# Two transformer blocks on one core: the MLP up-projections from upper and lower parts, for two batches at once, and another order of the first loads and tables

## The chip, the cores and the metric

The kernel runs on one core of one Trainium2 chip. The core has a tensor engine (PE; its weight loads, PEld, are listed apart), a vector engine (DVE), a scalar engine (ACT), POOL (GpSimd) and SP (SyncE), which here only issues DMAs. The metric is the device time of one launch in microseconds (us). Before the change three runs took 3546.16, 3546.41 and 3547.53 us, so the median is 3546.41 us.

## The reference

The input x is 64 batches of 128 rows of 128 values; each batch has one conditioning vector of 128 values and a context of 120 rows of 96. All is fp32. Two blocks follow each other, each of self-attention, cross-attention and an MLP, and each of these adds its result to x:

```python
# block 0, per batch; ada_ln normalizes rows, then scales and shifts them by t @ W + b
x = attn(ada_ln(x, t, n1_w, n1_b), itself, q1, k1, v1, o1_w, o1_b) + x
x = attn(ada_ln(x, t, n2_w, n2_b), context, q2, k2, v2, o2_w, o2_b) + x
a, gate = split(ada_ln(x, t, n3_w, n3_b) @ ff_w1 + ff_b1)      # 128 -> 2 x 512
x = (a * gelu(gate)) @ ff_w2 + ff_b2 + x                       # 512 -> 128
# block 1: rotary self-attention, rotary cross-attention on a normalized context, and
x = gelu(adaln(x) @ ff_w1 + ff_b1) @ ff_w2 + ff_b2 + x         # 128 -> 512 -> 128
```

An attention has 16 heads of 64; its q, k and v weights are 128 (or 96) by 1024.

## The kernel before, in words

Six stages run one after the other over the 64 batches: 0 self-attention, 1 cross-attention, 2 the gated MLP, 3 rotary self-attention, 4 rotary cross-attention, 5 the plain MLP. x stays in SBUF (`x_all`) all the time. The order of work on each engine is written out by hand: every engine has its own program of stage functions, and semaphores that count batches join them. A stage is a loop of steps, one for each batch (`over`: two steps unrolled, then a hardware loop of four steps a turn, then the last six unrolled); an attention stage that is followed by an MLP has three more (`run_out`).

In a step of an MLP (function `mlp` of each engine) DVE centres a later batch (`layer_norm`, L813), PE transposes it (`turn`, L1077), ACT scales and shifts it into `hT` (`modulate`, L550), and PE multiplies it with the up weights `w1` (`up`, L1306: eight blocks of 128 columns in the gated MLP, four in the plain one, each an fp32 product of 128 x 128 x 128, which the trace shows as two instructions). ACT applies Gelu and the bias (L705). In the gated MLP DVE multiplies the other half with it (`gated`, L1032). PE multiplies down (`down`, L1314: four blocks, eight instructions), POOL has added the bias to x beforehand (`add_bias`, L400), DVE adds the product to x (`add_product`, L827), takes the row statistics (`statistics`, L762, L766, L771), and POOL raises the variance to the power -1/2 (L389). `hT`, the banks of `up` and `hidT` are used in turn by even and odd batches; one bank serves all turns.

The projections to q, k and v are done in another way (`product`, L1084 to L1086): weights and input are split into an upper part, rounded to the type fp32r, and a lower part, the rest; three fp32r products (upper x upper, upper x lower, lower x upper) are added in PSUM. Q and K are projected for two batches at once, 256 columns wide (`project_qk`). ACT writes the upper part of the input (L552), POOL the lower (`input_lower`, L417). The weights are split by ACT (`part_hi`, L537) and DVE (`part_lo`, L794 and L797), for stage 0 ahead of everything and for each later attention in three steps near the end of the stage before it (`parts_at`, `PART_STEPS`: steps 58, 59 and 60; for stages 1, 3 and 4 that is in stages 0, 1 and 2). Raw weights wait in the buffers `rot_mul`, which a rotary stage uses itself.

A rotary step's DVE program is in this order: the reciprocal of the row sums of the batch before (`inverse`, L844), the addition to x and the statistics, the row maxima (L837) and rotary products (L878), a copy, and one rotary sum (`sums`, L888). POOL normalizes the probabilities (L412) when a reciprocal is there.

At the start SP issues all loads from its one queue: eight batches of x, q, k, v, the conditioning, seven weights of the scale and shift tables, eleven bias columns, the first output weights, the rest of x, the context and so on. PE waits for all of the tables' loads (`N_COND`), makes all tables' products (L1068, L1070), waits until DVE has made all five tables (`ada_tables`), and then turns four batches and projects q and k of the first two. The first scores (L1115) follow.

## Time and profile before

| | |
|---|---|
| median of three runs | 3546.41 us (3546.16 to 3547.53) |
| profiled execution | 3546.39 us, its span 3544.3 us |
| PE busy | 3469.9 us, 98% |
| DVE busy | 2839.0 us, 80% |
| ACT busy | 2787.0 us, 79% |
| POOL busy | 2028.7 us, 57% |
| MLP of block 0, first up-projection to last addition | 1593.3 to 1775.7 us |
| MLP of block 1, the same | 3412.2 to 3541.9 us |

Busy times of different engines overlap. Matmuls are pipelined, so a record of one is longer than the distance to the next; where it matters, distances between starts are taken. In the timeline a line gives the start, the time from there to the end of the group, the engine, the line of the kernel, the operation, the tiles and the count, and in brackets the idle time of the engine before it and what ended it.

### The profile page before, as it was taken

To read this page: it belongs to the slowest core of one execution; us is meant where nothing else is said; L and a number is where in the kernel's file an instruction comes from. 1 tells how busy PE (TensorE), PEld (TensorE's weight loads), DVE (VectorE), ACT (ScalarE), POOL (GpSimd) and SP (SyncE) were. 2 spreads that over 40 slices of the span, in tenths; PEclk is the share of its full clock that TensorE was granted. 3 is DMA by queue.
4 is the path that set the end of the run, shared out by engine and by line. 5 is a ranking of instruction groups with operands and counts; after the bars stand their busy time and mean duration, and the time that the engine had idled before them with its cause. 6 is when DMAs were issued, how large, how long until landed. Compare 5 with 4: busy or idle time off the path is not lost. (4 is left out here: it accounts for less than half of the span.)

```text
span 3544.3 us, 119687 instructions
## 1 busy us (share of the span) xinstructions
PE 3469.9 (98%) x39445; PEld 3194.6 (90%) x39445; DVE 2839.0 (80%) x7006; ACT 2787.0 (79%) x11281; POOL 2028.7 (57%) x2121
## 2 busy tenths in 40 slices
PE   7999999999999999999989999999999999999999
PEld 6999999999999999989978889898888888888889
DVE  6777777786666666677889999999999999999942
ACT  5878878888888888875568888888888888888877
POOL 3444444444444444443367777777777777777732
PEclk9999999999999999999999999999999999999999
DMA  6000000000000000000000000000000000000001
GB/s 145 0 0 0 0 0 0 0 18 2 0 0 0 0 0 0 0 24 0 11 9 0 0 0 0 0 0 0 1 2 0 0 0 0 0 0 0 1 15 34
DMA packets 33096, 23.16 MB, mean 7 GB/s; under 512 B 13087, under 2 KB 29535, under 8 KB 32991
## 3 DMA queue, kind: packets, MB, share of 16 engines
q1 hardware_dynamic: 32991, 21.81, 2.5%
q8 instruction: 60, 0.98, 0.1%
q14 instruction: 45, 0.37, 0.0%
HBM read 17.61 MB, written 4.19 MB: 6 GB/s over the span
## 5 line engine op out<-in xcount | busy, mean ns | idle before, releaser
L587 ACT ACTIVATE probs<-bank,neg_max 128x128 f32<-128x128 f32 (+1 forms) x4096 | 1438.3, 379 | 112.6 <-DVE neg_max L837 106.6
L412 POOL TENSOR_TENSOR probs<-probs,inv_sum 128x1024 f32<-128x1024 f32 (+1 forms) x512 | 943.4, 1843 | 766.6 <-DVE inv_sum L844 766.6
L587 ACT ACTIVATION_READ_ACCUMULATOR probs<-bank,neg_max 128x1 f32 x4096 | 912.9, 223 | 0.0
L837 DVE TENSOR_REDUCE neg_max<-bank 128x4 f32<-128x512 f32 (+1 forms) x1024 | 654.0, 659 | 31.0 <-PE bank L1129 17.3
L878 DVE TENSOR_TENSOR rot_mul<-bank,turns 128x512 f32<-128x512 f32 (+1 forms) x1024 | 644.8, 670 | 3.9 <-PE bank L1086 3.4
L596 ACT ACTIVATE probsT<-bank 120x512 f32<-120x512 f32 (+1 forms) x640 | 372.5, 609 | 279.1 <-PE bank L1139 278.9
L1139 PE MATMUL bank<-ident,probs 128*128 128x128 f32 (+1 forms) x4096 | 586.4, 276 | 3.9 <-POOL probs L412 1.6
L430 POOL TENSOR_TENSOR qT<-rot_mul 128x512 f32<-128x512 f32 x256 | 329.3, 1286 | 406.7 <-DVE rot_mul L878 406.7
L1152 PE MATMUL bank<-probsT,v 128*64 128x128 f32 (+1 forms) x8192 | 504.1, 276 | 4.6 <-ACT probsT L596 4.1
L1162 PEld LDWEIGHTS bank<-w_o,oT 128*128 128x128 f32 x4096 | 487.0, 192 | 20.8 <-DVE oT L859 2.9
L1162 PE MATMUL bank<-w_o,oT 128*128 128x128 f32 x4096 | 499.5, 275 | 1.8 <-DVE oT L859 0.9
L1139 PEld LDWEIGHTS bank<-ident,probs 128*128 128x128 f32 (+1 forms) x4096 | 455.7, 139 | 35.7 <-ACT kT L569 1.9
L1152 PEld LDWEIGHTS bank<-probsT,v 128*64 128x64 f32 (+1 forms) x8192 | 442.0, 137 | 41.0 <-ACT probsT L596 5.1
L851 DVE COPY probsT<-bank 128x512 f32<-128x512 f32 (+1 forms) x384 | 262.6, 684 | 87.7 <-PE bank L1139 87.7
L1084 PE MATMUL bank<-h_hi,w_q_hi 128*128 128x256 f32 x1024 | 320.6, 313 | 10.9 <-DVE rot_mul L878 6.9
L577 ACT ACTIVATE v<-bank 128x512 f32<-128x512 f32 (+1 forms) x512 | 320.5, 626 | 0.0
L389 POOL TENSOR_TENSOR rstd<-mean_var,minus_half 128x1 f32 (+1 forms) x384 | 208.4, 548 | 148.1 <-DVE mean_var L771 148.0
L1086 PE MATMUL bank<-h_hi,w_q_lo 128*128 128x256 f32 x1024 | 289.4, 283 | 0.0
L1085 PE MATMUL bank<-h_lo,w_q_hi 128*128 128x256 f32 x1024 | 287.9, 281 | 0.0
L1129 PE MATMUL bank<-kT,qT 32*128 32x128 f32 (+1 forms) x8192 | 266.2, 277 | 20.0 <-issue 8.2
L1129 PEld LDWEIGHTS bank<-kT,qT 32*128 32x128 f32 x8192 | 242.6, 188 | 45.8 <-issue 45.8
L844 DVE RECIPROCAL inv_sum<-row_sum 128x8 f32<-128x8 f32 x512 | 99.9, 195 | 223.6 <-ACT probs L587 223.6
(112 smaller groups left out, 7256.8 us busy)
## 6 DMA issues: line engine op xcount, KB each, us to landing
out<-x_all SPq DMA_DIRECT2D x64, 64.0 KB, 1.5
ctx_all<-in_ctx SPq DMA_DIRECT2D x1, 2880.0 KB, 35.1
rot_mul<-in_L_xcond_q SPq DMA_DIRECT2D x2, 512.0 KB, 6.1
w_o<-in_L_xcond_o_w SPq DMA_DIRECT2D x2, 512.0 KB, 13.2
rot_mul<-in_L_xcond_sa_wkv SPq DMA_DIRECT2D x2, 512.0 KB, 4.2
w<-in_L_xcond_ff_w SPq DMA_DIRECT2D x3, 256.0 KB, 4.4
rot_mul<-in_L_xcond_ca_wkv SPq DMA_DIRECT2D x2, 384.0 KB, 4.5
x_all<-in_x SPq DMA_DIRECT2D x1, 512.0 KB, 4.0
```

Source lines behind the costliest of these rows:

```text
L412: pool.tensor_tensor(pg, pg, r, ALU.mult).then_inc(p_ready, 1)
L430: pool.tensor_tensor((qT if i < 2 else kT)[:, tile:tile + 2, slot:slot + 2, 0:n], mul[:, :, 0, :, :], mul[:, :, 1, :, :], ALU.add).then_in ...
L577: act.activation(v[0:nk, par, BANK * half:BANK * (half + 1)], bank[src_bank][0:nk, :], ACT.Copy).then_inc(v_copied[half], 1)
L587: last = act.activation(probs[:, c_, k, 0:nk], bank[c_][:, k * nk:(k + 1) * nk], ACT.Exp, bias=neg_max[:, par, h:h + 1], accum_out=row_sum ...
L596: act.activation(probsT[0:nk, c_, :, :], bank[flex(st, par, f"T{c_}")][0:nk, :].rearrange("p (h n) -> p h n", h=HC), ACT.Copy).then_inc(pt ...
L837: dve.tensor_reduce(neg_max[:, par, HC * c_:HC * c_ + HC], bank[c_][:, 0:HC * st["nk"]].rearrange("p (h j) -> p h j", h=HC), AX_X, ALU.max ...
L878: last = dve.tensor_tensor(rot_mul[i % 2][:, u, :, :, 0:n], src, turns[:, 1 - u:3 - u, 0:n].unsqueeze(2).to_broadcast([P, 2, 2, n]), ALU.mult)
L1084: pe.matmul(dst, left["hi"], right["hi"], start=True, stop=False)
L1129: last = pe.matmul(bank[r][:, k * nk:(k + 1) * nk], qT[rows, 2 * k + e, slot, :], kT[rows, 2 * k + e, slot, 0:nk], start=(e == 0), stop=(e ...
L1139: last = pe.transpose(bank[flex(st, par, f"T{c_}")][0:nk, k * N:(k + 1) * N], probs[:, c_, k, 0:nk], ident[:, :])
L1152: last = pe.matmul(bank[flex(st, par, f"O{half}")][r * DH:(r + 1) * DH, k * N:(k + 1) * N], v[0:nk, 1 - par, h * DH:(h + 1) * DH], probsT[ ...
L1162: last = pe.matmul(bank[flex(st, par, "OUT")][:, 0:D], oT[:, k, :], st["wo"][:, k, :], start=(k == 0), stop=(k == QT - 1))
```

## The change

1. The MLPs' `up` multiplies two batches at once, 256 columns, from upper and lower parts of weights and input. A step does half of the column blocks of a pair. `modulate` writes upper parts in the MLPs too, and POOL the lower ones. Gelu and `gated` work on two batches, 256 columns an operation, two operations a step. Turns use two banks in turn and run one batch further ahead.
2. The up weights are split at the end of the last step of the attention before (`ff_part_hi`, `ff_part_lo`); the parts lie in the place of that stage's q weights. So the parts of stage 4's weights are made in steps 58 to 60 of stage 3, at the end of the step, and the raw weights wait in the place of the up weights.
3. At the start the table of stage 0 is made alone ahead of the turns; the other tables' products stand between the turns and the first projection, and DVE makes those tables at the end of step 0. ACT's queue loads q and k. PE does twelve transposes of the identity first and two after the first table's products. Two batches instead of four are turned before the first projection; the lower part of v is POOL's.

```diff
+WARM = (12, 2)
+ATTEND_LAG = 1
...
+            return w1_place[:, :] if st["s"] == 4 else rot_raw[m]
...
+        FED_BANK = (4, 5, 0, 1)
+        TURN_BANK = (4, 7)
...
-            k = st["s"] + 1
-            if isinstance(b, int) and b in PART_STEPS and k < len(parted):
+            k = {0: 1, 1: 2, 3: 3}.get(st["s"])
+            if k and isinstance(b, int) and b in PART_STEPS:
...
+        def ff_parts_at(st, b):
+            return stages[st["s"] + 1] if isinstance(b, int) and b == NB - 1 and st["s"] in (1, 4) else None
...
# SP
-                sp.dma_start(x[:, 0:few, :], x_in[:, 0:few, :]).then_inc(ld_x0, DMA_INC)
-                load_raw(0)
+                load("L0_xcond_n1_b", ld_n1_b)
                 sp.dma_start(cond[:, :], t["cond_1024"]).then_inc(ld_cond, DMA_INC)
-                for n in ADA + tuple(ada_cols):
-                    load(n, ld_cond)
+                sp.dma_start(x[:, 0:2, :], x_in[:, 0:2, :]).then_inc(ld_x0, DMA_INC)
+                load(ADA[0], ld_n1)
+                sp.dma_start(x[:, 2:few, :], x_in[:, 2:few, :]).then_inc(ld_x4, DMA_INC)
+                for n in ADA[1:]:
+                    load(n, ld_ada)
+                for m in "v":
+                    src = parted[0]["raw"][m]
+                    sp.dma_start(raw_w(parted[0], m)[0:src.shape[0], :], src).then_inc(ld_raw[m], DMA_INC)
+                for n in ada_cols:
+                    load(n, ld_cols)
...
+                    if s == 2:
+                        sp.wait_ge(ada_done, 4)
...
                 load_late(3)
+                load_late(4)
                 load_raw(3)
-                load_late(4)
+                sp.wait_ge(lo_done, 12)
                 load_late(5)
# POOL, mlp
                 def step(b, slot):
-                    add_bias(st, b)
+                    if off(st, b, 3):
+                        input_lower(*off(st, b, 3), (slot + 3) % SLOTS)
+                    if off(st, b, 0):
+                        add_bias(st, b)
                     if off(st, b, -2):
                         new_inv_std(*off(st, b, -2))
# ACT
+            def ff_part_hi(mst, st):
+                cols = mst["w1"].shape[1]
+                act.wait_ge(ld_w[mst["s"]], DMA_INC * len(load_order[mst["s"]]))
+                act.wait_ge(qk_ready, (st["kfirst"] + NB) * QK)
+                act.activation(w_part[mst["place"]]["q", "hi"][:, 0:cols], mst["w1"][:, :], ACT.Copy).then_inc(f_hi_done, 1)
...
+                        for m in "qk":
+                            act.dma_start(raw_w(st, m), st["raw"][m]).then_inc(ld_raw[m], DMA_INC)
+                        for i, m in enumerate("qk"):
                             part_hi(st, m, i)
+                        act.wait_ge(n1_done, 1)
+                    for b in range(2):
                         modulate(st, b, b, 4 + b)
...
+                        for i in range(QK):
+                            copy_qk(st, st, 0, 0, 0, i, 4 + i)
+                    for b in range(2, SLOTS):
+                        modulate(st, b, b, FED_BANK[b])
...
+                    for k in range(2):
+                        i = 2 * half + k
+                        col = FT + i if st["gated"] else i
+                        last = act.activation((gate if st["gated"] else hidT)[:, i, slot:slot + 2, :],
+                                              bank[half][:, 2 * N * k:2 * N * (k + 1)].rearrange("p (s n) -> p s n", s=2),
+                                              ACT.Gelu, bias=st["b1"][:, col:col + 1])
                     last.then_inc(gelu_done, 1)
# DVE
+            def ff_part_lo(mst):
+                cols = mst["w1"].shape[1]
+                dve.wait_ge(f_hi_done, 1 if mst["gated"] else 2)
+                hi, lo = (w_part[mst["place"]]["q", part][:, 0:cols] for part in ("hi", "lo"))
+                dve.tensor_tensor(lo, mst["w1"][:, :], hi.bitcast(F32), ALU.subtract).then_inc(f_lo_done, 1)
...
+                    if st["s"] == 0 and isinstance(b, int) and b == 0:
+                        other_tables()
...
                     products(*now, 3)
                     sums(*now, 3)
+                    weights(*now)
...
                 def step(b, slot):
+                    if off(st, b, 4):
+                        layer_norm(*off(st, b, 4), slot % 2)
+                    half = slot % 2
+                    if st["gated"] and off(st, b, 0):
+                        gated(b - half, slot - half, half)
                     if off(st, b, -2):
+                        add_product(*off(st, b, -2), 5 + slot % 2)
                         result_statistics(*off(st, b, -2))
# PE
+            for _ in range(WARM[0]):
+                pe.transpose(bank[7][:, 0:P], ident[:, :], ident[:, :])
+            pe.wait_ge(ld_cond, DMA_INC)
             pe.transpose(bank[0][:, 0:NB], cond[:, :], ident[0:NB, 0:NB]).then_inc(condT_ready, 1)
...
+            def other_products():
+                pe.wait_ge(ld_ada, DMA_INC * (len(ADA) - 1))
+                w = [ada_w[n][:, a * D:(a + 1) * D] for n in ADA[1:3] for a in range(2)] + [ada_w[n] for n in ADA[3:]]
+                for k, left in enumerate(w):
+                    last = pe.matmul(bank[3][:, k * NB:(k + 1) * NB], left, condT[:, :], start=True, stop=True)
+                last.then_inc(ada_ready, 1)
...
+                    for b in range(2):
+                        turn(st, b, b, FED_BANK[b])
+                    if st["s"] == 0:
+                        other_products()
...
+                def up(b, slot, half):
+                    right = {part: h_part[part][:, slot:slot + 2, :].rearrange("d s n -> d (s n)") for part in ("hi", "lo")}
+                    if not half:
+                        pe.wait_ge(parts_ready, b + (first + 2))
+                    for lin in range(1 + st["gated"]):
+                        wait(pe, hid_ready if lin else gelu_done, b + (kfirst - 1 + half))
+                        for k in range(2):
+                            col = ((FT if st["gated"] and not lin else 0) + 2 * half + k) * P
+                            left = {part: w_part[st["place"]]["q", part][:, col:col + P] for part in ("hi", "lo")}
+                            last = product(bank[2 * lin + half][:, 2 * N * k:2 * N * (k + 1)], left, right)
+                        last.then_inc(f_lin_ready if lin else f_gate_ready, 1)
...
                 def step(b, slot):
+                    half = slot % 2
+                    if off(st, b, 0):
+                        up(b - half, slot - half, half)
+                    if off(st, b, -2):
+                        down(b - 2, (slot + 2) % SLOTS)
+                    if off(st, b, 3):
                         pe.wait_ge(h_ready, b + (first + 2))
+                        turn(*off(st, b, 3), 1 - slot % 2, TURN_BANK[1 - slot % 2])
```

## Rows read from the trace of the kernel before

**Rows 1.** Stretches: length, busy us (instructions) by engine, granted clock, DMA share, GB/s.
```profile
17.00:20.00 3.00, 2.67 (x13) 2.48 (x12) 0.22 (x2) 0.00 (x0) 0.00 (x0) 1.00 0.94 287
1699.00:1750.00 51.00, 51.00 (x460) 51.00 (x459) 40.10 (x200) 28.76 (x93) 17.84 (x37) 1.00 0.00 0
3425.00:3520.00 95.00, 95.00 (x811) 92.66 (x810) 30.29 (x95) 70.68 (x238) 21.84 (x48) 1.00 0.11 32
```
**Rows 2.** Timeline, one step of the gated MLP: start, us, engine, line, operation.
```profile
1702.47 1.13 DVE L1032 SCALAR_TENSOR_TENSOR kT<-bank,b_L_xcond_ff_b,qT 128x128 f32<-128x128 f32 x4 [0.31 <-ACT qT L705]
1702.86 1.95 PE L1306 MATMUL bank<-hT,w 128*128 128x128 f32 x16
...
1704.64 0.27 PE L1077 MATMUL bank<-ident,xn 128*128 128x128 f32 x1
...
1704.74 0.16 DVE L771 TENSOR_TENSOR mean_var<-mean_var_new,zero_eps 128x2 f32 x1
1704.75 1.06 PE L1314 MATMUL bank<-w,kT 128*128 128x128 f32 x8
...
1705.26 1.12 DVE L1032 SCALAR_TENSOR_TENSOR kT<-bank,b_L_xcond_ff_b,qT 128x128 f32<-128x128 f32 x4 [0.35 <-ACT qT L705]
...
1705.65 1.95 PE L1306 MATMUL bank<-hT,w 128*128 128x128 f32 x16
```
**Rows 3.** Timeline of the plain MLP, two up-projections 48 steps apart.
```profile
3425.15 1.06 PE L1306 MATMUL bank<-hT,w 128*128 128x128 f32 x8
...
3521.07 1.06 PE L1306 MATMUL bank<-hT,w 128*128 128x128 f32 x8
```
**Rows 4.** Timeline, PE: two projections, fourteen of the same form between them.
```profile
31.28 0.28 PE L1084 MATMUL bank<-h_hi,w_q_hi 128*128 128x256 f32 x1
...
33.05 0.28 PE L1084 MATMUL bank<-h_hi,w_k_hi 128*128 128x256 f32 x1
```
**Rows 5.** Timeline of the start.
```profile
6.05 1.06 ACT L537 ACTIVATE w_q_hi<-rot_mul 128x1024 fp32r<-128x1024 f32 x1 [4.02 <-DMA rot_mul<-in_L_xcond_q]
...
15.14 2.82 PE L1068 MATMUL bank<-probs 128*128 128x64 f32 x12 [0.31 <-ACT probs L613]
...
23.51 0.46 ACT L550 ACTIVATE hT<-bank,shift_tab,scale_tab 128x128 f32<-128x128 f32 x1 [8.43 <-PE bank L1077]
...
24.21 0.46 ACT L550 ACTIVATE hT<-bank,shift_tab,scale_tab 128x128 f32<-128x128 f32 x1
24.46 0.45 POOL L417 TENSOR_TENSOR h_lo<-hT,h_hi 128x128 fp32r<-128x128 f32 x1 [15.32 <-ACT h_hi L552]
...
26.55 0.58 PE L1084 MATMUL bank<-h_hi,w_q_hi 128*128 128x256 f32 x1 [1.86 <-ACT h_hi L552]
...
35.32 2.06 PE L1115 MATMUL bank<-kT,qT 64*128 64x128 f32 x32 [1.04 <-DVE kT L867]
```
**Rows 6.** Timeline: the gated MLP's first up-projection and last addition.
```profile
1593.34 3.14 PE L1306 MATMUL bank<-hT,w 128*128 128x128 f32 x16
...
1775.66 0.29 DVE L827 TENSOR_TENSOR x_all<-bank,x_all 128x128 f32<-128x128 f32 x1 [0.31 <-PE bank L1314]
```
**Rows 7.** Timeline: a weight split in the gated MLP, and a rotary step's turn.
```profile
1762.43 1.06 ACT L537 ACTIVATE w_v_hi<-rot_mul 96x1024 fp32r<-96x1024 f32 x1 [1.18 <-DMA rot_mul<-in_L_xcond_ca_wkv]
...
1763.74 1.21 DVE L797 TENSOR_TENSOR w_v_lo<-rot_mul,w_v_hi 96x1024 fp32r<-96x1024 f32 x1
...
2206.78 0.19 DVE L844 RECIPROCAL inv_sum<-row_sum 128x8 f32<-128x8 f32 x1
...
2207.14 1.90 POOL L412 TENSOR_TENSOR probs<-probs,inv_sum 128x1024 f32<-128x1024 f32 x1
...
2207.82 1.23 DVE L771 TENSOR_TENSOR mean_var<-mean_var_new,zero_eps 128x2 f32 x1
```
**Rows 8.** Timeline: the last step of the second rotary stage.
```profile
3400.50 0.20 DVE L844 RECIPROCAL inv_sum<-row_sum 128x8 f32<-128x8 f32 x1 [2.16 <-ACT probs L587]
```

More of the change, by code:

```diff
@@ L412, in normalize, with lo_of_values @@
                 pool.tensor_tensor(pg, pg, r, ALU.mult).then_inc(p_ready, 1)
+            def lo_of_values():
+                rows = stages[0]["raw"]["v"].shape[0]
+                pool.wait_ge(hi_done, 3)
+                pool.wait_ge(lo_done, 2)
+                hi, lo = (w_part[stages[0]["place"]]["v", part][0:rows, :] for part in ("hi", "lo"))
+                pool.tensor_tensor(lo, raw_w(stages[0], "v")[0:rows, :], hi.bitcast(F32), ALU.subtract).then_inc(lo_done, 1)
             def input_lower(st, b, slot):
@@ L444, in attention @@
                                 rotated(st, st, e, e % 2, e - e % 2, i)
+                            if not e:
+                                for b in range(2, SLOTS):
+                                    input_lower(st, b, b)
                     if st["fore"]:
                         input_lower(st, SLOTS, 0)
+                pool.wait_ge(ld_w[st["s"]], DMA_INC * len(load_order[st["s"]]))
                 def bias(st, b, slot):
@@ L694, in mlp, with gelu @@
                 first, kfirst = st["first"], st["kfirst"]
-                def gelu(b, par):
-                    act.wait_ge(f_gate_ready, b + (kfirst + 1))
-                    col = FT if st["gated"] else 0
+                def gelu(b, slot, half):
+                    act.wait_ge(f_gate_ready, b + (kfirst + 1 + half))
                     if st["gated"]:
-                        wait(act, hid_ready, b + (kfirst - 1))
+                        wait(act, hid_ready, b + (kfirst - 1 + half))
                     else:
-                        wait(act, w_ready, b + (first - 1))
-                    for i in range(FT):
-                        dst = (gate if st["gated"] else hidT)[:, i, par, :]
-                        last = act.activation(dst, bank[par][:, i * N:(i + 1) * N], ACT.Gelu,
-                                              bias=st["b1"][:, col + i:col + i + 1])
+                        wait(act, w_ready, b + (first - 2))
+                    for k in range(2):
[4 more added lines that the diff above has]
+                                              ACT.Gelu, bias=st["b1"][:, col:col + 1])
@@ L1016, in rotary_step @@
                     sums(*now, 3)
+                    weights(*now)
                 over(dve, rotary_step if st["rot"] else plain_step)
@@ L1022, in mlp, with gated @@
                 first, kfirst = st["first"], st["kfirst"]
[L1024 to L1033 removed]
+                def gated(b, slot, half):
+                    dve.wait_ge(f_lin_ready, b + (kfirst + 1 + half))
+                    dve.wait_ge(gelu_done, b + (kfirst + 1 + half))
+                    wait(dve, w_ready, b + (first - 2))
+                    for k in range(2):
+                        i = 2 * half + k
+                        last = dve.scalar_tensor_tensor(
+                            hidT[:, i, slot:slot + 2, :].rearrange("p s n -> p (s n)"),
+                            bank[2 + half][:, 2 * N * k:2 * N * (k + 1)], st["b1"][:, i:i + 1],
+                            gate[:, i, slot:slot + 2, :].rearrange("p s n -> p (s n)"), ALU.add, ALU.mult)
@@ L1179, in attention @@
                                 pe.wait_ge(qk_copied[i], st["kfirst"] + e)
+                            if st["s"] == 0 and (e, i) == (0, 2):
+                                pe.wait_ge(lo_done, 2)
                             project_qk(st, e % 2, e - e % 2, i, 4 + i)
+                        if e == 0:
+                            for b in range(2, SLOTS):
+                                turn(st, b, b % 2, FED_BANK[b])
+                    pe.wait_ge(h_ready, st["first"] + SLOTS)
+                    if st["s"] == 0:
+                        pe.wait_ge(ada_copied, 1)
+                        pe.wait_ge(lo_done, 3)
                     if st["fore"]:
```

255 lines of the change are left out of this document (126 added, 129 removed).

## The prediction

> **What bounds the kernel now.** I read the page's spans first: one execution of 3544.3 us, 3546.39 us in all, so 2.1 us lie around the span; the median of the three runs is 3546.41 us, so a sum on the profiled time stands for the median. Then the table of stretches. In the gated MLP (1699 to 1750) the tensor engine (PE) is busy 51.00 of 51.00 us beside 40.10 for the vector engine (DVE), 28.76 for the scalar engine (ACT) and 17.84 for POOL; in the plain MLP (3425 to 3520) PE has 95.00 of 95.00 and ACT 70.68 [rows 1]. Busy records overlap, so the timeline decides: in the gated MLP one step lies between two first up-projections, 1702.86 and 1705.65, 2.79 us, and PE fills it: sixteen instructions of L1306 until the turn at 1704.64 (1.78 us, 0.111 each), the turn 0.11, eight of L1314 in 0.90 [rows 2]. DVE's own work in that step is 1705.26 - 1702.47 less the 0.35 in which it waits for ACT, 2.44 us. So PE is the bound there, and only shorter PE work shortens a step. In the plain MLP 48 steps take 3521.07 - 3425.15 = 95.92 us, 2.00 each, where seventeen PE instructions at 0.111 need 1.89: PE, with 0.1 of stall [rows 3]. Third, the timeline of the start: PE's first projection is at 26.55 and the first scores at 35.32, after all tables [rows 5]; from there PE has work without a break, so what the start gains stays gained.
>
> **The change, part by part.**
>
> *Up-projection.* Now each 128-column block and batch is an fp32 product, two instructions of 0.111 us. After, a block serves two batches with three fp32r products of 256 columns, the form of the Q/K projections, which follow one another at full clock every (33.05 - 31.28)/15 = 0.118 us [rows 4]. A gated step (half of a pair's blocks) has 12: 1.42 instead of 1.78. PE's step becomes 1.42 + 0.11 + 0.90 = 2.43, but 0.36 shorter; 64 steps give 23.0. Will DVE follow? Its gated product goes from four operations of 128 columns (1.12 us together [rows 2]) to two of 256. No row has this shape; below, the two cost half (0.56, if width is free), above the same 1.12 (if only columns count). I take 0.85, the middle, so that DVE needs 2.2 a step, with 1.9 and 2.44 as ends; at the upper end DVE, not PE, sets the step, 0.01 longer.
>
> The plain step becomes 6 x 0.118 + 0.11 + 0.90 = 1.72 on PE. But a chain is longer than before: a turned batch now needs two ACT operations and a subtraction on POOL ahead of the up-projection. From ACT's start to POOL's start is 24.46 - 23.51 = 0.95, POOL's own 0.45 [rows 5]; with 0.3 for the turn and about 0.2 for signals (estimated from the gaps between such rows) 1.9 us from the turn's start. For the second batch of a pair PE has one step in hand, 0.11 + 1.72 = 1.83. So some 0.07 is lost per pair; bounds are 0 and, if the latency is wholly unhidden once a pair, 0.5 a step. I take 1.75 a step: 0.25 x 64 = 16.0.
>
> *The MLPs' ends.* The gated MLP runs now from 1593.34 to its last addition at 1775.66 [rows 6]: 182.32, or 3.7 above 64 x 2.79. Part is the slow start: the first sixteen take 3.14 instead of 1.78. Part is the next attention's weight splitting in its last steps, which leaves. After, the first up-projection waits for a second batch and the subtraction: 0.70 (24.21 - 23.51) + 0.45 + 0.15 = 1.3 later. From 1594.64: two steps of up-projection alone, 2.84 + 0.22, and 2.0 for the low clock; 62 steps of 2.43 less three turns, 150.3; two last down-projections with a wait for the last gated half, 2.3. Sum 157.7, end 1752.3: 23.4 gained. Bounds 18 (nothing of the removed splitting shows, 0.08 a step lost) and 26. The plain MLP has the same longer ramp and nothing removed: 16.0 - 2.0 = 14.0; bounds 7 and 18.
>
> *The start.* Now PE waits for every column load before the first transpose, makes all tables (twelve products in 2.82, so 0.235 each, in fact twenty), and then turns. After, only the first table stands ahead of the turns; sixteen other product instructions stand between turns and projection and wait for six loads. The first 1 MB (x and q) is in at 6.05, and the engines move 287 GB/s [rows 1, 5]; 2.2 MB must be in for those products, since q, k, two pieces of x, conditioning and seven tables come first or beside: 6.05 + 1.2 MB/287 = 10.2. The products: 16 x 0.235 = 3.8, 14.0. Two passes of 24 projections at 0.118 are 5.7, the turns of batches 2 and 3 0.25, copies at the end (ACT now makes all four of the first pass and two more modulations between) 1.0: scores at 21.0 instead of 35.32, 14.3 gained. Lower bound: the 8.77 us from first projection to scores stay (22.8) and the products wait 1.5 longer: 11.0. Upper: products at 0.111 and loads at 8.5: 17.5. That the clock is still low for the products is assumed; the warming transposes may lift it.
>
> On the two queues, the row says that at 17 to 20 us the DMA engines are 94% busy at 287 GB/s with one queue [rows 1]. The Trainium skill (DMA: Bandwidth & Descriptors, "Issuing engines are not separate DMA queues") says that DMAs started by different engines run on the same 16 DMA engines and only issue time is saved. By that rule the loads end at 10.2 as above; if q and k cost the other queue nothing, they would end near 7, and the start would gain 17.
>
> *Put back on DVE.* The remaining tables are fourteen small DVE operations at the end of attention step 0; DVE waits for ACT there now, so I take 0.5 of their cost; bounds 0 and 3.
>
> *Weight splitting moved.* Stage 4's q, k and v parts go from the gated MLP's tail into the last steps of the first rotary stage, at the end of a step: ACT 1.06 and DVE 1.21 in a row [rows 7]. Queued behind on DVE are the reciprocal of the next step's chain (2206.78), and POOL's normalisation (2207.14) waits for it; the reciprocal would come some 2.2 us later, because ACT is free only about then. In that stage PE and DVE are both nearly full, so I take 1.8 for each of three: 5.5. Bounds 1 (slack swallows it) and 9 (DVE's operation runs beside POOL's). The plain MLP's own split sits the same way at the end of the last step before it: ACT 0.5, DVE 0.65, ahead of the reciprocal that starts at 3400.50 as soon as ACT is done [rows 8]; 1.7 late. The gated MLP's split lies where DVE waits for ACT: 0.5; bounds of these two together 0 and 4.
>
> Other edits (the banks' order, the late loads' order, waits moved behind the fill) I cost at nothing: their transfers have hundreds of us, and the second rotary fill's earlier start is eaten by POOL's two subtractions in it. Uncovered, they could cost 1.
>
> Sum on 3546.39: -23.4 - 14.0 - 14.3 + 0.5 + 5.5 + 1.7 + 0.5 = -43.5, so **3503 us**.
>
> **Rivals.**
> A. The chain in the plain MLP, not PE, sets its step: a wait takes the place of the work removed. For: the chain of 1.9 against 1.83 in hand, and the 0.1 stall that is there now. Against: two turn banks instead of one. At 1.95 a step the gain there falls from 14.0 to 1.2: 3516 us.
> B. The start gains nothing beyond the tables, because the first attention's fill or its output weights bind: scores at 31 instead of 21. For: PE waits for them ahead of its loop, and on SP's queue they stand behind twenty other loads. Against: x's rest and the context, which fill the engines until after 30 us, stand behind them. 3513 us.
> C. Slower. In the rotary stage the tiny DVE operation on two SBUF tensors starts at 2207.82 and takes 1.23, to 2209.05, where POOL's normalisation, from 2207.14 for 1.90, ends at 2209.04; in the MLP the same operation takes 0.16 [rows 2, 7]. So POOL can hold DVE up. The change gives POOL a 0.45 subtraction in each MLP step. If it and the bias addition and the power (about 0.45 to 0.55 each) each held DVE's centring and statistics up in full, DVE's step would be 2.2 + 1.4 = 3.6: 0.8 x 64 = 52 lost instead of 23.4 gained: 3578 us. Slower overall from a DVE step of about 3.1 us on. Against: today bias and power cost the MLP step nothing visible. The Trainium skill (GPSIMD Engine Reference, "1. Specifications") has the rule behind it: POOL's SBUF interfaces are shared with the vector engine and contend with its two-port modes or two SBUF inputs; the rotary rows agree.
> D. The up-projection doesn't run at 0.118 in the MLP (at 0.149 nothing is won per gated step): both MLPs gain little, 3535 us. For: nothing in the rows; the same shapes run at 0.118 for 3 us on end.
>
> **How the numbers follow.** Forecast 0.62, A 0.14, B 0.12, C 0.04, D 0.05, 0.03 for something unnamed. The forecast's own bounds, not all at one end at once, give 3490 to 3514; A and B's neighbourhood adds little above, so the range is 3489 to 3517. What can be told from no change is 0.2%, 7 us. Forecast, A, B and D lie beyond it on the fast side; C on the slow side, and a strong D or the unnamed may be no change: 0.93, 0.03, 0.04.
>
> **What would show it.** In the profile after: L1306's successor in 256-column groups 0.118 apart; gated steps 2.43 apart, plain ones near 1.75; first scores near 21; three steps at the end of the first rotary stage about 1.8 longer; DVE's two gated operations below 1.12 together. Wrong if gated steps are DVE's, not PE's, or if PE waits in each pair of the plain MLP for POOL's subtraction.

## The result and the profile after

The changed kernel takes 3523.47 us (median; 3522.60 to 3524.19) against 3546.97 us of the kernel before in the same session: ratio 0.9933, 95% interval [0.9916, 0.9950]. That is 23.5 us gained where 43.5 were forecast, outside the range of 3489 to 3517. The profiled execution has a span of 3521.8 us against 3544.3, 22.5 less.

Reading the same four points in both traces gives a balance:

| piece | forecast | measured | read at |
| --- | --- | --- | --- |
| start | -14.3, +0.5 | -12.1 | first scores at 23.26 instead of 35.32 |
| gated MLP with both ends | -23.4, +0.5 | -11.4 | first rotary scores at 1771.28 instead of 1794.70, less 12.1 |
| rotary stages, splitting moved in | +5.5 | +6.0 | last batch's rotary scores at 3372.34 instead of 3389.77 |
| end of the last rotary step, plain MLP | +1.7, -14.0 | -5.1 | rest of the span |

A piece is the reading of one execution. Eight kernels of the experiments begin with the same program as the changed one; their first scores stand between 23.05 and 24.55, so the start's gain is 10.8 to 12.3, and a difference of about 1 us in one piece says little.

The two MLPs hold nearly all of the miss. First, the same two stretches as in [rows 1] (length, busy us and instructions by engine, granted clock, DMA share, GB/s), in the changed kernel:

```profile
1610.00:1730.00 120.00, 114.69 (x952) 110.65 (x951) 88.06 (x406) 69.24 (x180) 65.06 (x135) 1.00 0.00 0
3420.00:3500.00 80.00, 79.43 (x656) 75.20 (x655) 27.81 (x88) 69.37 (x175) 38.41 (x88) 1.00 0.12 36
```

PE, which filled the gated stretch before, is now idle for 5.3 of 120 us, and DVE is busy for only 88: by shares nothing is full. The timeline of the gated MLP, four steps of PE and of DVE (start, us, engine, line, operation, idle before it and what the profile thinks ended that):

```profile
1660.97 0.27 PE L1178 MATMUL bank<-ident,xn 128*128 128x128 f32 x1
...
1663.62 0.27 PE L1178 MATMUL bank<-ident,xn 128*128 128x128 f32 x1
...
1664.30 0.35 DVE L890 TENSOR_SCALAR xn<-x_all,mean_var,rstd 128x128 f32 x1 [0.75 <-PE bank L1178]
...
1666.03 0.27 PE L1178 MATMUL bank<-ident,xn 128*128 128x128 f32 x1
...
1666.94 0.35 DVE L890 TENSOR_SCALAR xn<-x_all,mean_var,rstd 128x128 f32 x1 [0.46 <-issue]
...
1667.20 0.87 DVE L1125 SCALAR_TENSOR_TENSOR kT<-bank,b_L_xcond_ff_b,qT 128x256 f32<-128x256 f32 x2
...
1668.20 1.15 PE L1427 MATMUL bank<-w,kT 128*128 128x128 f32 x8 [0.48 <-DVE kT L1125]
...
1669.19 0.27 PE L1178 MATMUL bank<-ident,xn 128*128 128x128 f32 x1
...
1669.48 0.34 DVE L890 TENSOR_SCALAR xn<-x_all,mean_var,rstd 128x128 f32 x1 [0.35 <-PE bank L1178]
...
1671.62 0.27 PE L1178 MATMUL bank<-ident,xn 128*128 128x128 f32 x1
...
1672.01 0.35 DVE L890 TENSOR_SCALAR xn<-x_all,mean_var,rstd 128x128 f32 x1 [0.35 <-PE bank L1178]
```

The turns (L1178) close PE's steps: 2.65, 2.41, 3.16 and 2.43, together 10.65 us, so 2.66 a step. Two of four are what was forecast for all. In the long one the down-projection waits 0.48 for a gated product, which DVE starts at 1667.20 although its up-projection was through at about 1665.3: DVE is behind. DVE's own steps, from L890 to the next L890, come to 10.65 as well, and in them it is idle only ahead of L890, the centring: 0.75 + 0.46 + 0.35 + 0.35 = 1.91, or 0.48 a step; the 0.75 stands at each turn of the loop of four steps. The profile puts most of that down to PE's turn. But the centring at 1664.30 is of the step whose turn buffer was freed by the turn of 1660.97, long done; and twice the label is "issue", nothing at all. The forecast's 2.2 of work for DVE is right to 0.01 (8.74 over four steps); the gaps are what it left out.

The plain MLP, the same view:

```profile
3468.35 0.27 PE L1178 MATMUL bank<-ident,xn 128*128 128x128 f32 x1
...
3468.78 0.46 ACT L603 ACTIVATE hT<-bank,shift_tab,scale_tab 128x128 f32<-128x128 f32 x1 [0.19 <-PE bank L1178]
...
3469.67 0.46 POOL L449 TENSOR_TENSOR h_lo<-hT,h_hi 128x128 fp32r<-128x128 f32 x1 [1.03 <-ACT h_hi L604]
...
3470.06 0.27 PE L1178 MATMUL bank<-ident,xn 128*128 128x128 f32 x1
...
3470.26 0.38 PE L1185 MATMUL bank<-h_hi,w_q_hi 128*128 128x256 f32 x1
...
3471.95 0.27 PE L1178 MATMUL bank<-ident,xn 128*128 128x128 f32 x1
...
3473.66 0.27 PE L1178 MATMUL bank<-ident,xn 128*128 128x128 f32 x1
...
3475.69 0.27 PE L1178 MATMUL bank<-ident,xn 128*128 128x128 f32 x1
```

The chain from the turn at 3468.35 over ACT and POOL to the up-projection at 3470.26 is 1.91 long, in the next pair (3471.95 to 3473.98) 2.03; steps are 1.71, 1.89, 1.71, 2.03, on the mean 1.84 instead of 2.00 before [rows 3] and of the forecast 1.75.

The start, PE alone:

```profile
7.28 0.36 PE L1157 MATMUL bank<-ident,probs 64*128 64x64 f32 x1 [2.81 <-DMA probs<-in_cond]
...
10.94 3.68 PE L1172 MATMUL bank<-w 128*128 128x64 f32 x16 [0.34 <-DMA w<-in_L_xcond_b_w]
...
14.37 0.56 PE L1185 MATMUL bank<-h_hi,w_q_hi 128*128 128x256 f32 x1
...
17.08 0.41 PE L1185 MATMUL bank<-h_hi,w_k_hi 128*128 128x256 f32 x1
...
17.57 0.29 PE L1185 MATMUL bank<-h_hi,w_k_hi 128*128 128x256 f32 x1
...
23.26 2.06 PE L1216 MATMUL bank<-kT,qT 64*128 64x128 f32 x32 [1.41 <-DVE kT L944]
```

The weights of the other tables are in at 10.9 (forecast 10.2), the products end at 14.4 (14.0). Then twelve projections lie between 14.37 and 17.08, 0.22 apart, and in this execution only from about 17.3 on do they follow at the 0.118 that the forecast used throughout.

The end of the first rotary stage: POOL's power operation, one a step, and one split with what is queued behind it.

```profile
2497.50 0.55 POOL L413 TENSOR_TENSOR rstd<-mean_var,minus_half 128x1 f32<-128x1 f32 x1
...
2521.34 1.16 ACT L584 ACTIVATE w_k_hi<-w 96x1024 fp32r<-96x1024 f32 x1
...
2522.53 1.22 DVE L868 TENSOR_TENSOR w_k_lo<-w,w_k_hi 96x1024 fp32r<-96x1024 f32 x1 [1.72 <-ACT w_k_hi L584]
...
2523.68 0.19 DVE L921 RECIPROCAL inv_sum<-row_sum 128x8 f32<-128x8 f32 x1
...
2540.94 0.55 POOL L413 TENSOR_TENSOR rstd<-mean_var,minus_half 128x1 f32<-128x1 f32 x1
```

Three steps in 43.4 us where 37.4 is usual (12.3 and 12.6 in turn); the reciprocal waits behind DVE's half of the split, as foreseen.

### The profile page after: what moved, and what is told of

Its sections match the earlier page's. It is cut to its first block and busy times, and to the rows that moved or that the text cites. A ratio compares the mean times of both kernels' runs of the same rounds, so it can differ in the third digit from the quotient of the medians.

```text
span 3521.8 us, 118898 instructions
## 1 busy us (share of the span) xinstructions
PE 3447.1 (98%) x39075; PEld 3163.7 (90%) x39075; DVE 2825.7 (80%) x6878; ACT 2800.2 (80%) x11157; POOL 2088.2 (59%) x2250
## 5 line engine op out<-in xcount | busy, mean ns | idle before, releaser
L1185 PE MATMUL bank<-h_hi,w_q_hi 128*128 128x256 f32 x1408 | 440.8, 313 | 13.9 <-DVE rot_mul L955 8.2
L1187 PE MATMUL bank<-h_hi,w_q_lo 128*128 128x256 f32 x1408 | 398.7, 283 | 0.0
L1186 PE MATMUL bank<-h_lo,w_q_hi 128*128 128x256 f32 x1408 | 397.1, 282 | 0.0
L603 ACT ACTIVATE hT<-bank,shift_tab,scale_tab 128x128 f32<-128x128 f32 x384 | 181.9, 474 | 183.1 <-PE bank L1178 132.4
L1185 PEld LDWEIGHTS bank<-h_hi,w_q_hi 128*128 128x128 f32 x1408 | 268.1, 190 | 60.0 <-DVE rot_mul L955 47.1
L449 POOL TENSOR_TENSOR h_lo<-hT,h_hi 128x128 fp32r<-128x128 f32 x384 | 202.8, 528 | 172.4 <-ACT h_hi L604 116.2
## 6 DMA issues: line engine op xcount, KB each, us to landing
w_o<-in_L_xcond_o_w SPq DMA_DIRECT2D x2, 512.0 KB, 12.9
```

Of the source, the lines that this page charges most:

```text
L1185: pe.matmul(dst, left["hi"], right["hi"], start=True, stop=False)
L1186: pe.matmul(dst, left["hi"], right["lo"], start=False, stop=False)
L1187: return pe.matmul(dst, left["lo"], right["hi"], start=False, stop=True)
```

## Experiments

All times are medians of four runs; "below" and "above" are against the changed kernel's 3523.47. The kernel before came out at 3546.2 to 3546.9 in the three sessions. The four runs of one kernel lie 0.6 to 6.4 us apart (the changed kernel's 1.6), so a difference of medians under about 2 us shows nothing by itself; there the rows have to show it. Diffs are shortened.

**Is the gated MLP bound by DVE's gaps?** Three kernels. In the first, the centring's two waits on the stage before stand once ahead of the loop; the third, on the turn that frees its buffer, stays.

```diff
-                    dve.wait_ge(x_done, b + (first - NB + 1))
-                    dve.wait_ge(rstd_ready["new"], b + (first - NB + 1))
+                dve.wait_ge(x_done, st["first"])              # once, ahead of the loop
+                dve.wait_ge(rstd_ready["new"], st["first"])
```

> In both MLPs the two waits of the centring operation (L890) on earlier stages' counters stand once ahead of the loop instead of in every step; nothing else changes. Theory D: the gated MLP is bound by the vector engine's own order of work, 2.66 us a step (10.65 per four steps), of which 0.48 are gaps in which it waits for no other engine; fewer instructions ahead of L890 shorten the 0.35 gap to 0.15 to 0.25, a step to about 2.5, the whole by 6 to 10 us. Rival H: the tensor engine is held by the handshake of a pair (down-projection waits for the gated product of the step before), whatever the gap is; unchanged within 2 us.

Measured 3513.16, 10.3 below. The gap ahead of the centring (here L892) in its trace:

```profile
1653.20 0.35 DVE L892 TENSOR_SCALAR xn<-x_all,mean_var,rstd 128x128 f32 x1 [0.19 <-PE bank L1182]
...
1655.58 0.35 DVE L892 TENSOR_SCALAR xn<-x_all,mean_var,rstd 128x128 f32 x1 [0.19 <-issue]
```

0.35 has become 0.19, and at the loop's turn 0.75 has become 0.59. DVE's steps are three of 2.38 and one of 2.78, PE's turns three of 2.42 and one of 2.65, 2.48 on the mean for both. So DVE still sets the pace a little, although PE in the stretch 1610 to 1730 is busy for 120.00 of 120.00. The two waits never waited for anybody, as taking them out of the loop moved nothing but the gap; the instructions themselves were the 0.16.

In the second, on top of the first, DVE's operations are the same but woven, so that no operation of the statistics follows directly the one it reads; four more steps are unrolled on DVE and POOL:

```diff
+   layer_norm(b + 4); bn_stats(b - 3)
+   gated(b, 0); bn_aggr(b - 3); gated(b, 1); mean_var(b - 3); add_product(b - 2)
-   layer_norm(b + 4); gated(b); add_product(b - 2); bn_stats, bn_aggr, mean_var(b - 2)
```

> The same waits ahead of the loop, and in the gated MLP the vector engine's step is woven: the statistics of an addition are made one step later, each of their three operations behind one that it doesn't depend on. Same operations, same number. Theory D: the vector engine's step falls below the 2.43 us of the tensor engine, so steps are 2.43 apart and the whole is 13 to 15 us shorter. Rival H: the handshake stays, steps stay near 2.66, within 2 us of the changed kernel.

3512.02, 11.5 below: every step of the loop is 2.42, and DVE now waits for PE ahead of its gated product (21.7 us in 140). The gain is less than expected: only 56 of the changed kernel's 64 steps lie in the loop (the unrolled ones at its end were at 2.3 to 2.6 already), the first two steps are 0.9 longer, and in the profiled execution the start is 1.2 later (first scores at 24.44).

Third, PE is given less to do.

```diff
-                            last = product(bank[...], left, right)
+                            pe.matmul(dst, left["hi"], right["hi"], start=True, stop=False)
+                            last = pe.matmul(dst, left["lo"], right["hi"], start=False, stop=True)
```

> Leaves out one of the three products of each up-projection block (lower part of the input by upper part of the weights) in both MLPs; the lower part is still made and waited for. The tensor engine has 4 x 0.118 = 0.47 us less in a gated step, 0.24 less in a plain one. Theory D: gated steps stay at 2.66; in the plain MLP each pair is the chain of 1.91 and one step of the tensor engine, 1.71 - 0.24, so 0.12 a step; the whole 8 us shorter. If the tensor engine bounds both (H): gated steps fall by 0.47, the whole by 35 to 45 us.

3513.64, 9.8 below. The turns in its gated MLP:

```profile
1646.64 0.27 PE L1178 MATMUL bank<-ident,xn 128*128 128x128 f32 x1
...
1648.59 0.27 PE L1178 MATMUL bank<-ident,xn 128*128 128x128 f32 x1
...
1651.81 0.27 PE L1178 MATMUL bank<-ident,xn 128*128 128x128 f32 x1
...
1653.76 0.27 PE L1178 MATMUL bank<-ident,xn 128*128 128x128 f32 x1
...
1657.29 0.27 PE L1178 MATMUL bank<-ident,xn 128*128 128x128 f32 x1
```

1.95, 3.22, 1.95, 3.53: 10.65 for four, to the hundredth what it was, though PE has a fifth less to do (1.95 instead of 2.43). PE doesn't bound this loop. Of the 11.1 us by which the profiled execution is shorter, 6.4 lie behind the last rotary scores (the plain MLP, steps of 1.89, 1.48, 2.01, 1.48, as the chain theory has it), 2.8 between block 0's last attention scores and the first rotary ones, so at the gated MLP's ends, and 1.6 in the rotary stages.

**Is the plain MLP bound by the chain?**

```diff
+                        turn(*off(st, b, 3), ...)
                     if off(st, b, -2):
                         down(b - 2, (slot + 2) % SLOTS)
-                        turn(*off(st, b, 3), ...)
```

> In both MLPs the tensor engine turns the later batch ahead of the down-projection instead of behind it. Theory C: the plain MLP's step, 1.84 us on the mean of four (1.71, 2.03, 1.71, 1.90), holds 0.13 of waiting for the chain turn, two scalar operations, subtraction on POOL, 1.91 us long; turned 0.9 earlier it is covered, steps fall to 1.71 to 1.75, the whole by 6 to 8 us. The gated MLP doesn't move by theory D. Rival: the pauses come from the scalar engine's own step or from instruction issue; plain steps stay at 1.84.

3520.01, 3.5 below. The plain MLP's turns:

```profile
3442.63 0.27 PE L1178 MATMUL bank<-ident,xn 128*128 128x128 f32 x1
...
3444.34 0.27 PE L1178 MATMUL bank<-ident,xn 128*128 128x128 f32 x1
...
3446.05 0.27 PE L1178 MATMUL bank<-ident,xn 128*128 128x128 f32 x1
...
3447.78 0.28 PE L1178 MATMUL bank<-ident,xn 128*128 128x128 f32 x1
```

1.71 to 1.73 each: the pauses are gone, some 7 us over 56 steps. Of that 2.4 are lost in the gated MLP, where four steps now take 10.82 (2.43, 2.65, 2.47, 3.27) instead of 10.65. The order that suits one MLP is not the other's.

**What does the splitting cost in the rotary stage?** Once without DVE's half, once with the halves of k and v on POOL a step later.

```diff
-                        part_lo(*parts)                        # DVE, all three
+                        dve.memset(met_slot["new"][:, :], 0.0).then_inc(lo_done, 1)
```

> Leaves out the vector engine's half (the lower parts, 1.2 us each) of splitting the second rotary stage's three weights in steps 58 to 60 of the first rotary stage; the scalar engine's half stays. In the changed kernel these three steps take 14.6, 14.1 and 14.7 instead of 12.3 to 12.6, 5.3 us together. Theory S: the price is the two operations in a row, ahead of the reciprocal; without the second one 1 to 2 of the 5.3 stay, the whole falls by 3 to 4.3 us. Rival: the scalar engine's operation ahead of its copies (or the load into the staging place) sets the step alone; the whole falls by less than 1.

3521.59, 1.9 below. The steps fall to 13.4, 13.0 and 13.6, together 40.0 instead of 43.4, so DVE's half costs 3.4. The other 2.6 of the 6.0 above the usual steps are put down to ACT's half by subtraction only; the kernel before, which splits nothing there, has two steps of 13.2 and 13.0 too. The median moved by 1.9 only. By the points of the table, the rotary stages of the profiled execution are 4.2 shorter, and the start is 0.6, the gated MLP 0.9 and the end 1.2 longer, in places where the program is the same.

```diff
+                    if parts and parts[1] != "q":              # POOL, parts of the step before
+                        part_lo(*parts)
```

> The lower parts of the k and v weights of the second rotary stage are made by POOL a step later, in a gap of 1.66 us in which it waits for the vector engine, instead of by the vector engine; q stays. Theory S: these two steps lose most of their 2 us each; POOL's own operation (about 1.9) sticks out of its gap by 0.3 to 0.7: the whole falls by 2 to 3 us. Rival P: an operation of POOL holds the vector engine's small ones up, as its normalisation does in every rotary step, and nothing is gained, or 1 us lost.

3522.31, 1.2 below: four steps at 14.6, 12.5, 13.8 and 13.6 instead of 14.6, 14.1, 14.7 and 12.9, 1.8 less. POOL's two subtractions take 2.44 and 2.38, not 1.9, and stick out of the gap by that much more. Between the two theories, nearer to S.

**What does the split at the end of the last rotary step cost?**

```diff
-            ... b == NB - 1 and st["s"] in (1, 4)
+            ... b == {1: NB - 1, 4: NB}.get(st["s"])
```

> The plain MLP's weight is split in the run-out step behind the last rotary step (scalar engine: behind its first two copies of transposed probabilities; vector engine: behind the statistics), where both wait for PE, instead of ahead of the last reciprocal. Theory S: the reciprocal comes 1.5 to 1.7 us earlier (at 3383.1 instead of 3384.7), and the whole is 1.2 to 1.8 us shorter. Rival: the last rotary step's end is set by something else; within 0.5 us.

3521.96, 1.5 below; the last two reciprocals are 3.22 apart (3379.17 and 3382.39) instead of 4.84 (3379.86 and 3384.70): 1.6, against the 1.7 of the forecast.

**The start.** First no warming transposes, then thirty-three, the additional ones at the front, behind the conditioning's transpose and behind the first turns.

```diff
-WARM = (12, 2)
+WARM = (0, 0)
```

> Without the fourteen warming transposes. In the changed kernel the tensor engine's products and projections follow one another every 0.21 to 0.235 us until 17.3 us and every 0.118 from there. Theory N: the transposes end at 4.5, idle time follows, and they change nothing; first scores at 23.3, the whole within 1 us. Rival: they bring the fast pitch forward; without them it comes later than 17.3, first scores 1 to 3 us later.

```diff
-WARM = (12, 2)
+WARM = (24, 3, 2, 4)
```

> Thirty-three warming transposes in four places instead of fourteen in two, so that the tensor engine has next to no idle time from 1.6 us on. Theory W: the slow pitch lasts as long as it does because of the pauses between 4.5 and 8.5 us; without them the products and the first projections run at 0.118, 1.4 us are won in the projections and up to 1.5 in the products (if the loads, in at 10.9, allow): first scores at 20.5 to 22, the whole 1.5 to 3 us shorter. Rival: the fast pitch comes at 17.3 whatever was done before; first scores at 23.3 to 24.2.

Without: 3524.31, 0.8 above; projections run 0.21 apart until 19.4, first scores at 24.16. With thirty-three: 3521.90, 1.6 below. Its PE:

```profile
13.56 0.36 PE L1187 MATMUL bank<-h_hi,w_q_hi 128*128 128x256 f32 x1 [0.49 <-POOL h_lo L449]
...
15.06 0.28 PE L1187 MATMUL bank<-h_hi,w_k_hi 128*128 128x256 f32 x1
...
21.18 1.05 PE L1218 MATMUL bank<-kT,qT 64*128 64x128 f32 x14 [1.48 <-DVE kT L944]
```

Twelve projections take 1.50 instead of 2.71, and the scores come 2.1 earlier, before those of every execution with fourteen transposes. That is what theory W says. But it is one execution: the medians' ranges overlap (3520.39 to 3524.85 against 3522.60 to 3524.19), and the last kernel below has the same transposes and not the gain. Nor is theory N refuted: in the eight other kernels with the changed kernel's start the slow pitch ends anywhere between 16.6 and 20, and first scores stand at 23.05 to 24.55, so the 19.4 and 24.16 without transposes lie inside. That the fourteen transposes of the change help is not shown.

Then the two queues.

```diff
-                            act.dma_start(raw_w(st, m), st["raw"][m]).then_inc(ld_raw[m], DMA_INC)   # q, k
+                    sp.dma_start(raw_w(parted[0], m), parted[0]["raw"][m]).then_inc(ld_raw[m], DMA_INC)
```

> The first two weights (q, k) are loaded on SP's queue, behind the conditioning input, the first two batches and the first table's weights, instead of on the scalar engine's own. Theory R: both queues share the DMA engines, so what lies on the other queue (1 MB, in by 7.0 us) keeps the conditioning input, issued at 1.26, from landing before 7.2; on one queue it lands at 3 to 4.5, the first table comes earlier, the six other tables' weights still land at 10.5 to 11.5, and first scores stay within 22.5 to 24.5 us: the whole within 1.5 us. Rival: the second queue adds throughput; without it the tables' weights land 3 us later, first scores at 25.5 to 27, the whole 2 to 3.5 us longer.

```profile
4.39 0.35 PE L1157 MATMUL bank<-ident,probs 64*128 64x64 f32 x1
...
12.14 3.68 PE L1172 MATMUL bank<-w 128*128 128x64 f32 x16 [4.82 <-DMA w<-in_L_xcond_b_w]
```

3524.99, 1.5 above. With q and k out of the way the conditioning input is there 2.9 us earlier (4.39 instead of 7.28): what lies on the other queue does take the DMA engines' time. But the tables' weights come 1.2 later (12.14 instead of 10.94; 0.7 to 1.3 against all the executions with the changed kernel's start), past what theory R allowed and short of the rival's 3. First scores, at 24.32, lie inside the spread. The Trainium skill (DMA: Bandwidth & Descriptors, "Issuing engines are not separate DMA queues") says that both share the engines and issue time alone is saved; the two rows agree, if about 1 us is what the second queue's issue is worth here, which no run tells apart from the new order of the loads.

**Do the gaps bind elsewhere, and do the repairs add up?** The waits of the first experiment out of every loop but the first stage's, behind six unrolled steps; then that together with the turn ahead of the down-projection in the plain MLP alone, the split in the run-out, and thirty-three warming transposes.

```diff
-                if st["s"]:
+                if st["s"] and not isinstance(b, int):
+                    pass                                       # waited for once, ahead of the loop
+                elif st["s"]:
```

> The two waits of the centring operation on the stage before stand once, ahead of the loop, in every stage but the first, and behind the first six steps, so that they hold nothing up. Theory D: in the gated MLP steps of 2.42 us and 11 to 14 us; in the rotary stages, where the vector engine is busy 94%, its step loses the instructions too, 0.1 to 0.2 of 12.5 us in 128 steps: 25 to 38 us in all. Rival: the tensor engine, 98.6% busy there, bounds the rotary stages; only the MLP's 11 to 14 us.

> Together: those waits ahead of the loops, the turn ahead of the down-projection in the plain MLP alone, the split in the run-out, and the thirty-three warming transposes. If the four causes are separate, the gains add: 11 to 14 (more if the rotary stages follow), 8 less what the end gives back (4 to 8), 1.2 to 1.8, 1.6 to 2: 18 to 26 us below the changed kernel, 3497 to 3506; 3475 to 3495 if the rotary stages gain. If they hide one another: 3505 to 3512.

The first: 3511.40, 12.1 below; in the profiled execution 10.7 of it lie in the gated MLP, and the rotary steps stay at 12.2 to 12.6 in the first and 12.6 to 12.8 in the second stage. There the rival was right: DVE, though busy 94%, has the 0.16 to spare. The second: 3500.77, ratio to the kernel before 0.9869 [0.9852, 0.9885], 22.7 below the changed kernel. The separate gains are 12.1, some 7, 1.5 and 1.6, 22.2 together. In its plain MLP turns are 1.71 or 1.72 apart throughout, in the gated one 2.42 with one of 2.54 in four. In the profiled execution, the slowest of the four (3505.21; the others 3498.77 to 3500.89), the gated MLP is 10.7 shorter than in the changed kernel and the part behind the last rotary scores 8.2, so these three causes add. The start's gain is missing in it, though the transposes are there:

```profile
15.00 0.56 PE L1200 MATMUL bank<-h_hi,w_q_hi 128*128 128x256 f32 x1
...
17.70 0.41 PE L1200 MATMUL bank<-h_hi,w_k_hi 128*128 128x256 f32 x1
```

Twelve projections take 2.70 again, and the first scores stand at 24.55 instead of 21.18. In this execution PE was idle for 1.34 ahead of the conditioning's transpose at 7.78 (0.42 in the other), and its granted clock, 1.00 until 9, reads 0.50 from 10 to 19. Whether that pause is the reason was not tried. This version is faster than both.

## Why the prediction missed, by its own steps

**Gated MLP, forecast -23.4, measured -11.4: the step that failed.** PE's step of 2.43 is right: it stands in two of four steps, and in all as soon as DVE's gaps shrink. DVE's 2.2 is right as work; its largest term, 0.85 for the two wide operations, was the middle of two bounds, and that 0.87 came is luck. What failed is "so that DVE needs 2.2 a step": it counts DVE's operations and gives it no idle time of its own. In the changed kernel 0.35 stands ahead of the centring in two steps of four, 0.46 and 0.75 in the others, 0.48 on the mean, and the first three experiments show that no other engine causes it. DVE's step is 2.66, above PE's 2.43. "Wrong if gated steps are DVE's, not PE's" stood in the forecast; the upper end of 2.44 for DVE's need had the same gap missing.

The forecast had taken the one gap in the old step, 0.35 ahead of the gated product [rows 2], for a wait for ACT, and so DVE for an engine with time in hand. As a reading of that gap this holds:

```profile
1704.03 1.14 ACT L705 ACTIVATE qT<-bank,b_L_xcond_ff_b 128x128 f32<-128x128 f32 x4 [1.26 <-PE bank L1306]
...
1706.30 0.34 DVE L813 TENSOR_SCALAR xn<-x_all,mean_var,rstd 128x128 f32 x1
```

ACT's Gelu ends at 1705.17 and the gated product starts at 1705.26, and from 1600 to 1756 each follows its Gelu's end by 0.08 to 0.10. The old centring (L813) has no gap ahead of it: it stood behind the gated product, 1.1 us long, and the change puts it at the head of the step, behind the short statistics. That this place is why it gets a gap was not tried by itself, and how much of the old 0.35 DVE would have needed without ACT no run shows.

**Plain MLP, forecast -14.0, measured -6.7 (-5.1 with the split's +1.6).** The chain was estimated at 1.9 and is 1.91, in every other pair 2.03. What was mis-sized is what PE has in hand: 0.11 + 1.72 = 1.83 counted the turn as a stretch of its own, while the up-projection starts 0.02 behind it; in hand are 1.73. So pairs lose 0.18 and 0.32 in turn instead of 0.07: 1.84 a step, not 1.75, 10.2 gained instead of 16.0 in steps. Rival A's mechanism was at work in part, and with it the second sign of being wrong: PE waits in each pair for POOL's subtraction. From the first up-projection to the end of the span 10.6 are indeed gained, but 3.9 are lost ahead of it, where 2.0 were forecast: from the last reciprocal to that up-projection the way is 15.60 (3384.70 to 3400.30) instead of 11.66 (3400.50 to 3412.16). The longer ramp is 1.5 of it (first turn to first up-projection 2.53 instead of 1.06). The other 2.5 lie in PE's work on the last batch of the rotary stage. Its product of probabilities and v, in the changed kernel and in the one before:

```profile
3389.73 3.62 PE L1253 MATMUL bank<-probsT,v 120*64 120x128 f32 x32 [0.88 <-ACT probsT L648]
```

```profile
3404.71 1.97 PE L1152 MATMUL bank<-probsT,v 120*64 120x128 f32 x32 [0.94 <-ACT probsT L596]
```

The granted clock reads 0.50 from 3388 to 3392 in the changed kernel and 1.00 at the same place in the one before. PE had been idle for 2.66 ahead of the work at 3386.91, which waits for the late reciprocal, against 1.06 before. With the split moved out of the way the idle time is 1.06 again, and this product is still slow in one of two executions (3.32; in the last kernel 1.97), so that the pause is the cause is not shown.

**Start, forecast -14.3, measured -12.1.** Loads (10.9 for 10.2) and products (14.4 for 14.0) came as worked out. Missed: the first pass of projections, 4.3 for 2.85, as half of it was still at the slow pitch, which the prediction had assumed for the products and dropped behind them; and the copies behind the last projection, 1.6 for 1.0. In other executions of the same start the slow pitch lasts up to 2.5 us longer.

**Weight splitting, forecast +5.5, measured +6.0.** 5.1 of it come in the steps 58 to 61 (three of them 6.0 above the usual, while the kernel before has two of 13.2 and 13.0 there); the rest is spread over both rotary stages. The order behind it (ACT, DVE, reciprocal, normalisation) is what the rows show. The plain MLP's split: 1.6 for 1.7.

**Rivals.** C didn't come: POOL's subtraction stands in each step, and in the loop DVE's operations keep their times (0.28 the addition, 0.16 the last one, as before). Its mechanism does show in two unrolled steps at the end, where an operation of POOL with two inputs happens to run beside DVE's last one:

```profile
1742.09 0.46 POOL L424 TENSOR_TENSOR x_all<-x_all,b_L_xcond_ff_b 128x128 f32<-128x128 f32 x1
```

```profile
1742.17 0.40 DVE L842 TENSOR_TENSOR mean_var<-mean_var_new,zero_eps 128x2 f32<-128x2 f32 x1
```

It takes 0.40 there (0.44 in the next step, at 1744.14) and ends with POOL's. The Trainium skill (GPSIMD Engine Reference, "1. Specifications") says that POOL shares its SBUF interfaces with the vector engine, whose operations with two SBUF inputs contend for them; these rows agree. It costs the MLP about 0.5 us in all. B and D didn't come either: first scores at 23.26, and 0.118 between products in both MLPs.

## What to carry to other kernels

An engine's step is its work and its gaps: before a gap is called slack, look at when the named releaser ended. If the gap ends the same short time behind it in every step (0.09 here), it is a wait; if the releaser was long done and the gap keeps its size, it belongs to the engine. A gap can also appear where an operation is moved to. When the fullest engine is relieved, add up the next one's step from start to start, not from busy times. And a chain through three engines is compared with what the waiting engine really has in hand, from the chain's start to the next use, read between starts.

## What was not expected of the hardware

- Two waits that were satisfied long before cost DVE 0.16 us a step (gap 0.35 with, 0.19 without), and going round the loop of four steps 0.40 more (0.75 instead of 0.35 ahead of L890; 0.59 instead of 0.19 without the waits). In the unrolled steps at the end of the changed kernel's gated MLP, where addresses are constants, the same operations follow with next to no gap, 2.03 us a step instead of 2.53:

```profile
1738.22 0.35 DVE L890 TENSOR_SCALAR xn<-x_all,mean_var,rstd 128x128 f32<-128x128 f32 x1
...
1740.25 0.35 DVE L890 TENSOR_SCALAR xn<-x_all,mean_var,rstd 128x128 f32<-128x128 f32 x1
```

That constant addresses are the reason was not tried. The Trainium skill (VectorE: DVE Perf Modes, "The DRAIN you can't avoid") tells of eight copies that took the same time with a semaphore after each as with one at the end; here it is two waits ahead of an operation, whose counts move with the step, and they cost the 0.16; for this loop the measurement decides.

- The granted clock reads 1.00 in both of these stretches of the start, while the projections of the first lie 0.21 apart (256 columns at 1.2 GHz are 0.213) and those of the second 0.118 (at 2.4 GHz 0.107):

```profile
12.00:15.00 3.00, 3.00 (x16) 3.00 (x16) 2.42 (x12) 1.41 (x2) 2.35 (x3) 1.00 0.42 97
17.50:18.50 1.00, 1.00 (x10) 1.00 (x10) 0.00 (x0) 0.79 (x2) 1.00 (x1) 1.00 1.07 342
```

At the start of this execution the pitch, not that column, tells the level; in the last kernel's execution, at the same slow pitch, the column does read 0.50. PE had had no pause of note since 10.94 when the pitch changed at 17.3. With the thirty-three transposes it ran its projections at 0.118 from the first in one execution and at 0.21 in the other.
